# A four-layer graph network: selection reads its node numbers from PSUM, and the mixed slot's sum moves to another bank

### Which function is being tuned?

```python
# layer 0: row = edge_index[0], col = edge_index[1]
h = jnp.einsum('nd,od->no', x, W) + b
out = segment_sum(h[col], row, num_segments=6250)
# layer 1
agg = segment_sum(h[src], dst, num_segments=6250)
z = relu(((1.0 + eps) * h + agg) @ W1 + b1) @ W2 + b2      # then layernorms
# layer 2
msgs = edge_vals[:, None] * x[edge_col]
agg = segment_sum(msgs, edge_row, num_segments=6250)
h = (1.0 + eps[0]) * x + agg                               # two matmuls with batch norms follow
# layer 3: attention over the edges, then layernorm
```

### Which lines change?

The 128 node numbers are copied into PSUM bank 7 once per layer, and the selection of 8 slots reads them there and no longer from SBUF. The mixed slot's sum had its place in bank 7; it goes to bank 6 in the first and third layer and to bank 4 in the second. Since bank 4 holds the transposes in the second layer, TensorE there waits for ScalarE's copy of the last transposes before it writes the mixed slot's sum of the third group of a round.

```diff
-        cross_sum = ps[:, 7, 0:D]
+        node_no = ps[:, 7, 0:P]
+        cross_sum = [ps[:, bank, 0:D] for bank in (6, 4, 6)]
...
                 if first:
                     wait(pe, sem["cross_ready"], bin_of(r, k) + (layer * T + 1))
                     wait(pe, sem["added"], n - BIN)
-                    nc.tensor.matmul(cross_sum, sel_x[:, :], ring[:, (2 + k) % RG * G, 0:D], start=True,
+                    if layer == 1 and k == 2 and r >= 1:
+                        pe.wait_ge(sem["xT_sbuf"], XS[1] + r)
+                    nc.tensor.matmul(cross_sum[layer], sel_x[:, :], ring[:, (2 + k) % RG * G, 0:D], start=True,
                                      stop=True).then_inc(sem["summed"], 1)
...
                 into, done = (other, "one_ready") if layer == 2 else (sel[:, k % 2, :, :], "sel_ready")
-                v.tensor_tensor(into, iota[:, :].rearrange("p (o e) -> p o e", o=1).to_broadcast([P, G, P]),
+                v.tensor_tensor(into, node_no.rearrange("p (o e) -> p o e", o=1).to_broadcast([P, G, P]),
                                 m[:, bass.ds(g * G, G), 1:2].to_broadcast([P, G, P]), ALU.is_equal).then_inc(sem[done], 1)
...
-                    v.tensor_tensor(dst, cross_sum, dst, ALU.add).then_inc(sem["added"], 1)
+                    v.tensor_tensor(dst, cross_sum[layer], dst, ALU.add).then_inc(sem["added"], 1)
...
             def aggregate_all(layer, during):
+                link(v.tensor_copy(node_no, iota[:, :]))
                 select(layer, -1, 2)
```

### Where does the old version spend its time?

One profiled execution on the slowest core, in us unless ns is written; L12 is line 12 of the kernel. 1 busy time (PEld: TensorE's weight loads), 2 busy tenths in 40 slices (PEclk: granted clock), 3 DMA queues, 4 the chain that ended last, 5 costly groups with the idle time before them and its releaser, 6 DMA issues. The chain is left out here.

```text
span 7023.8 us, 70285 instructions
## 1 busy us (share of the span) xinstructions
PE 3717.7 (53%) x13440; PEld 2702.2 (38%) x13440; DVE 3574.3 (51%) x11602; ACT 1411.3 (20%) x4446; POOL 3938.2 (56%) x4035
## 2 busy tenths in 40 slices
PE   5535445532555555455555545555555555555555
PEld 4323333322333333244333424444443444444444
DVE  8363543455444444455555544444454555555555
ACT  1000000000000000000000012222224345555555
POOL 1646555633666667566666646666660355555553
PEclk8767777765666666677777767767677777777777
DMA  3111111111333333233333323333330222222223
GB/s 99 42 30 41 36 39 39 42 28 55 94 97 96 96 96 97 76 92 94 92 89 94 90 67 91 90 91 90 90 88 10 85 78 78 79 80 80 77 79 60
DMA packets 257373, 520.90 MB, mean 74 GB/s; under 512 B 88217, under 2 KB 128621, under 8 KB 257139
## 3 DMA queue, kind: packets, MB, share of 16 engines
q0 software_dynamic: 179984, 423.92, 21.6%
q1 hardware_dynamic: 77155, 94.66, 4.6%
HBM read 483.72 MB, written 34.57 MB: 74 GB/s over the span
## 5 line engine op out<-in xcount | busy, mean ns | idle before, releaser
L633 POOL DMA_INDIRECT ZT<-table,meta_dst x1616 | 1571.3, 972 | 1348.5 <-PE ps L1164 488.5
L1154 PE MATMUL ps<-ZT,xT 128*128 128x256 f32 x4704 | 1652.9, 510 | 1118.0 <-DVE ACC L1745 731.0
L633 POOL DMA_INDIRECT ZT<-table,meta_src x1568 | 1562.4, 996 | 826.8 <-issue 376.9
L1154 PEld LDWEIGHTS ps<-ZT,xT 128*128 128x128 f32 x4704 | 1157.7, 258 | 1606.5 <-issue 752.9
L1745 DVE TENSOR_TENSOR ACC<-ps,ACC 128x256 f32 x2352 | 998.1, 424 | 1276.3 <-issue 479.3
L594 POOL DMA_INDIRECT rec_src<-ZT x800 | 769.8, 962 | 711.6 <-DVE ZT L1667 475.8
L1164 PE MATMUL ps<-ZT,xT 128*128 128x256 f32 x1664 | 612.7, 546 | 564.6 <-ACT xT L906 409.3
L1164 PEld LDWEIGHTS ps<-ZT,xT 128*128 128x128 f32 x1664 | 466.3, 288 | 694.6 <-DVE X L2051 491.1
L1661 DVE SCALAR_TENSOR_TENSOR meta_src<-ps,bc 128x256 f32<-128x256 f32 x800 | 291.6, 421 | 674.5 <-remote 516.6
L1115 PE MATMUL ps<-bias,ones 128*128 128x256 bf16 x800 | 255.6, 319 | 628.6 <-DVE ZT L1667 430.5
L1116 PE MATMUL ps<-ewW,xT 128*128 128x256 f32 x1600 | 570.7, 459 | 0.0
(11 more groups left out here) (412 smaller groups left out, 4314.2 us busy)
## 6 DMA issues: line engine op xcount, KB each, us to landing
ACC<-in_edge_attr SPq DMA_DIRECT2D x200, 240.0 KB
ZT<-table,meta_dst POOLq DMA_INDIRECT x1616
ZT<-table,meta_src POOLq DMA_INDIRECT x1568
rec_src<-ZT POOLq DMA_INDIRECT x800
table<-X SPq DMA_DIRECT2D x98, 128.0 KB
table<-ZT SPq DMA_DIRECT2D x49, 128.5 KB
table<-z SPq DMA_DIRECT2D x12, 512.0 KB
out<-X SPq DMA_DIRECT2D x48, 128.0 KB
```

The source lines that it names most:

```text
L633: pool.indirect_dma_start(ring[:, s % R, 0:width], None, table[layer], bass.IndirectOffsetOnAxis(ap=ids[:, s, 0:1].bitcast(I32), axis=0)). ...
L1154: nc.tensor.matmul(slot_sum(j), sel[:, k % 2, j, :], ring[:, (2 + k) % RG * G + j, 0:D], start=True, stop=True).then_inc(sem["summed"], 1)
```

### What were the times without the change?

| What | us |
|---|---|
| Median of 3 runs | 7017.24 |
| Range of the runs | 6999.03 to 7071.05 |
| Profiled execution, time | 7025.78 |
| Profiled execution, span of the profile | 7023.8 |
| First aggregation layer, about | 1677 to 2857 |
| Second aggregation layer, about | 2857 to 4101 |
| Third aggregation layer, about | 4101 to 5265 |
| Busy over the whole span: GpSimd | 3938.2 |
| Busy over the whole span: TensorE matmuls | 3717.7 |
| Busy over the whole span: VectorE | 3574.3 |

### What was expected?

It took GpSimd's gathers to set the pace of the aggregation layers about 85% of the time. Of 95 us of stall removed, 65 to 70 us, after returned waits, were to reach the end: 6950 us, range 6885 to 7015.

### Faster or slower?

Run time went up by 2.6%.

The changed kernel took 7217.73 us, the median of 10 runs (7198.13 to 7232.11), beside 7030.46 us for the kernel before on the same chip. The ratio is 1.0265, with a 95% interval of 1.0244 to 1.0287: slower by 2.65%. Measured a second time, with five runs, it was 1.0269 (1.0246 to 1.0293). The runs were taken in several sets, and the kernel before took about 7030 us in most of them and 6910 us in one. What makes the sets differ isn't known. So runs are compared by their ratio to the kernel before, measured in the same set.

A forecast was written before the change was run, and what follows sets the result against it.

The forecast's parts named there:

- I count some 5 us: Second layer: the new wait is for a copy TensorE waited for some microseconds later anyway, so it costs some 5 us.
- sets the pace about 85% of the time: Aggregation layers: GpSimd's gathers set the pace, 3039 of 3588 us, so 65 to 70 of 95 us reach the end.
- the 95 us put down to the selections: Aggregation layers: some 95 us of gather stall come from the 294 selections with two SBUF operands.
- the 118 us of all stalls: Aggregation layers: gathers averaging 997 and 992 ns against 945 undisturbed make 118 us of stall on GpSimd.
- The 516 us of waits: Aggregation layers: GpSimd's other idle time, 516 us, is waits, mostly for ring places that TensorE frees.
- the return of ring places: TensorE frees the ring places GpSimd's gathers need; a ring filling sooner returns some of the 95 us as waits.
- The longer selection: VectorE: a selection reading PSUM takes an estimated 0.04 us longer, 12 us in all, on an engine mostly with slack.
- The strongest way to a slower time: Ring waits take all the gain; longer selection and new wait lie on TensorE's and VectorE's path: about 7040 us.
- A time slower by over 1%: Whole kernel: outcome given chance 0.08, beside 0.46 for faster by over 1% and 0.46 for within 1%.

### Why was the prediction wrong?

**The main cause.** The change makes TensorE wait for ScalarE's copy of the transposes ahead of the mixed slot of each third group of the second layer, since that slot's sum now shares bank 4 with the transposes. That wait is what made the kernel slower. TensorE stood 186.0 us in it, the second layer grew by 189 us, and the whole by 187. With the mixed sum in bank 5 and the wait gone, and selection still from PSUM, the kernel took 0.9992 of the time before. With the wait as the only change to the kernel before it took 1.0208 and, measured again, 1.0193. With the mixed sum in bank 5 and the wait put back it took 1.0268. That 186.0, 189 and 187 us lie so close is in part chance: with the wait alone TensorE stood 213.4 us in it, and the kernel lost 143 us.

**The step that failed worst: "I count some 5 us" for the new wait.** The reasoning was that TensorE waited for this copy some microseconds later anyway. It did, but only 13.2 us over the layer, because it computed a mixed slot and eight slot sums between the transposes and the copy. The old wait was short because of the work in front of it; the new one stands in front of that work. The step needed the time from the end of the transposes to the end of the copy, and the timeline of the kernel before shows it: in one round transposes at 3422.56 to 3423.68, the copy at 3431.33 to 3431.90, 8.2 us; in the 23 rounds 5.6 to 12.3 us, together 216 us. That is close to the 186.0 to 226.9 us that TensorE stood in the wait in the profiles that have it with the copy in its old place. It marks the upper end of the cost here and is not the cost itself, since with the wait alone the kernel lost 129 and 143 us. The copy is late because it stands on ScalarE behind a normalization whose scales VectorE works out only after the additions of the second group. With the copy ahead of that normalization, and the wait kept, TensorE waited 22.3 us and the kernel took 1.0016 of the time before.

**The step on GpSimd: "sets the pace about 85% of the time", worth 65 to 70 us.** The mechanism was right: two SBUF operands stall the gathers beside them, and taking one away saved 109.5 us of GpSimd's time, between the 95 us put down to the selections and the 118 us of all stalls. The price was wrong. With the mixed sum in bank 5 and no wait, the change took 0.9992 (0.9974 to 1.0011) of the time before: no gain beyond the measurement. Side by side, with selection from PSUM the gathers of the first layer were busy 36.4 us less than with selection from SBUF and idle 41.8 us more, and the layer took 1163.5 us in place of 1157.5; in a second pair it took 1183.6 in place of 1176.3. The sum of busy time and gaps between gathers was 85% of the layers, but that is a share, not a pace. The 516 us of waits beside it already said that GpSimd is in part held back by the return of ring places. One memset more on GpSimd ahead of each 8 gathers, some 53 us by estimate, gave 44 to 55 us more time, as a GpSimd that sets the pace would, but in the profile 9.1 and 1.6 us of it in the first and third layer and 43.3 us in the second. So that the gain didn't reach the end is shown; what sets the pace of the ring is not settled.

**The longer selection: 0.04 us each, 12 us.** It isn't there. The selection took 1.22 us from PSUM as from SBUF (medians 1224 and 1226 ns). The difference of two additions with 256 elements did not carry over to it.

**The strongest way to a slower time** had the right parts, waits that take all of the gain and the new wait on TensorE's path, but gave 7040 us, 23 us above the 7017 us of the kernel before, since the wait stood in it too as a matter of a few microseconds and not of 130 to 190. A time slower by over 1%, as it came, had a chance of 0.08.

**What stays open.** The wait costs 0.6 to 0.8% more beside a selection from PSUM (1.0265 to 1.0269) than beside one from SBUF (1.0193 and 1.0208), and the bank of the mixed sum has no part in it. Side by side the second layer took 1435.2 us with the change and 1397.7 us with the wait alone, 37.5 us less. A difference of 32.1 us stands at one place of VectorE. Its idle time before it adds a job's own rows, which the transposes wait for, was 78.4 us with the change and 46.3 with the wait alone:

```profile
L1828 DVE SCALAR_TENSOR_TENSOR ACC<-X,col,ACC (+1 forms) x49 | 23.1, 485 | 78.4 <-issue 78.4
```

```profile
L1826 DVE SCALAR_TENSOR_TENSOR ACC<-X,col,ACC (+1 forms) x49 | 22.4, 483 | 46.3 <-issue 46.3
```

It was 69.9 us with the wait put back beside bank 5, 36.9 us with bank 5 and no wait, and 42.1 us in the kernel before. In the kernel's program VectorE loads registers there, and the profile names nothing that it waits for. That this place makes the 37.5 us isn't shown: with the change TensorE stood 51.7 us longer ahead of the transposes, but 32.7 us less in the wait for the copy (194.2 us against 226.9). What lengthens the idle time was not tried.

### What carries over to other kernels?

Before a wait is moved ahead of other work, take the distance from the event that starts the work waited for to its end, from the timeline and over all rounds; the old wait's idle time is only what the work in between left over. And look at what stands ahead of the awaited instruction on its own engine: with the copy put ahead of a normalization that doesn't concern it, the same change cost 0.16% in place of 2.65%. A stall that goes away on an engine with idle time is worth its price only if that engine's own waits don't grow by as much, so read who ends them before counting the gain.

### What did the runs show that was not expected?

A gather on GpSimd that starts inside a selection with two SBUF operands is mostly held up, and a selection that starts inside a gather is not: in the kernel before, 233 gathers took 106 us longer in all, and 190 selections kept their 1.21 to 1.25 us.

The first and third layer take a faster GpSimd and a slightly slower one almost alike (36.4 us less busy time gave no shorter first layer; some 18 us more in each gave 9.1 and 1.6 us), while the second layer answered 18 us with 43; each of these is a single profile, and differences of 10 us are within their scatter.

TensorE's granted clock in the second layer was lower where TensorE stood longer: 0.73 of full speed before, 0.67 with the change and 0.74 with bank 5 and no wait, each a mean between TensorE's two levels of 1.2 and 2.4 GHz. The loss isn't a matter of slower matmuls: at 0.67 they were busy 661.67 us in the layer, before 678.40.
